# Two k projections interleaved by chunk, and v over four banks, in the opening of a gated cross-attention kernel

### What is the reference?

```python
x = x + tanh(g_xattn) * attention(layernorm(x), ctx, ctx)
x = x + tanh(g_ffn) * channel_mix(layernorm(x))

def attention(query, key, value):      # 16 heads of 64, keys within 128 of the query
    q, k, v = (heads(a @ W) for a, W in ((query, Wq), (key, Wk), (value, Wv)))
    scores = where(abs(i - j) > 128, -inf, q @ k.T / 8)
    return merge(softmax(scores) @ v) @ Wo

def channel_mix(x):
    x_prev = x shifted down by one row, zeros first
    xr, xk = mu_r * x + (1 - mu_r) * x_prev, mu_k * x + (1 - mu_k) * x_prev
    return sigmoid(xr @ W_r.T) * (square(relu(xk @ W_k.T)) @ W_v.T)
```

### What was edited?

The weight chunk of k of pair 1 is loaded and split third instead of eleventh, and x is loaded after ten chunks instead of nine. The first two k jobs run together: for each ctx chunk the three matmuls of step 0, then those of step 1, in what are the score banks. The four v tiles of batch element 0 also run chunk by chunk, into four banks; the x transposes, which stood between the v jobs, come behind all of them. The two jobs on ctx of element 1 that were in the opening (v tiles 0 and 1) stay there, reordered with q. The high part of k gets a second buffer (2 KB more), so the second one's copy doesn't wait until the first is doubled. Low parts of chunks 6 and 8 of the new order are VectorE's, 7, 9, 10 and 12 GpSimd's.

```diff
--- before.py
+++ after.py
@@ -91,14 +91,13 @@
 
 
 def startup():
-    out = [split("ctx", 0, 0), split("k", 0)] + [split("ctx", 0, d) for d in range(1, DT)]
-    out += [split("v", 0, d) for d in range(DT)]
-    out += [job("k", 0), ("stats", 0, 0), job("v", 0, 0, 0), ("stats", 0, 1), ("apply", 0, 0), split("q", 0),
-            job("v", 0, 0, 1), ("apply", 0, 1), ("stats", 0, 2), ("stats", 0, 3), split("k", 1),
-            job("x", 0, 0), job("v", 0, 0, 2), ("apply", 0, 2), ("apply", 0, 3), split("ctx", 1, 0), job("x", 0, 1),
-            job("v", 0, 0, 3), job("x", 0, 2), job("x", 0, 3), split("ctx", 1, 1), job("k", 1),
-            split("ctx", 1, 2), job("q", 0), split("ctx", 1, 3), ("stats", 1, 0), split("q", 1), ("stats", 1, 1),
-            job("v", 1, 0, 0), ("apply", 1, 0), ("stats", 1, 2), job("v", 1, 0, 1), ("apply", 1, 1), ("stats", 1, 3),
+    out = [split("ctx", 0, 0), split("k", 0), split("k", 1)] + [split("ctx", 0, d) for d in range(1, DT)]
+    out += [split("v", 0, 0), split("v", 0, 1), job("k", 0), split("v", 0, 2), job("k", 1), split("v", 0, 3)]
+    out += [("stats", 0, 0), ("stats", 0, 1), ("apply", 0, 0), ("apply", 0, 1), split("q", 0), ("stats", 0, 2), ("stats", 0, 3),
+            ("apply", 0, 2), ("apply", 0, 3), split("ctx", 1, 0), split("ctx", 1, 1), job("v", 0, 0, 0), job("v", 0, 0, 1),
+            job("v", 0, 0, 2), job("v", 0, 0, 3), job("x", 0, 0), job("x", 0, 1), job("x", 0, 2), job("x", 0, 3),
+            split("ctx", 1, 2), split("ctx", 1, 3), job("v", 1, 0, 0), ("stats", 1, 0), split("q", 1), ("stats", 1, 1),
+            job("q", 0), ("apply", 1, 0), ("stats", 1, 2), job("v", 1, 0, 1), ("apply", 1, 1), ("stats", 1, 3),
             job("q", 1), ("apply", 1, 2)]
     out += [("scores", 0, 0), job("x", 1, 0), ("apply", 1, 3), job("x", 1, 1), job("v", 1, 0, 2), ("scores", 0, 1),
             job("x", 1, 2), job("x", 1, 3), job("v", 1, 0, 3), ("scores", 0, 2)]
@@ -153,7 +152,7 @@
 FIRST_STAGE = 10
 RING = 3
 
-BY_VECTOR = [c for n, c in enumerate(CHUNKS[:15]) if n not in (6, 8, 9, 10, 12)]
+BY_VECTOR = [c for n, c in enumerate(CHUNKS[:15]) if n not in (7, 9, 10, 12)]
 BY_POOL = [c for c in CHUNKS if c not in BY_VECTOR]
 HEADS_BY_POOL = [(0, 0), (0, 1)]
 WARM_UP = 5
@@ -204,7 +203,7 @@
 
 
 START_JOBS = len([u for u in PARTS_OF_PLAN[0] if u[0] == "job"])
-BANK_OF = [n % 4 if n < START_JOBS else n % 2 for n in range(len(JOBS))]
+BANK_OF = [4, 5] + [n % 4 if n < START_JOBS else n % 2 for n in range(2, len(JOBS))]
 
 
 def weights_for(name, s):
@@ -224,7 +223,7 @@
 
     with ExitStack() as es:
         KB = 1024
-        arena_bytes = 216 * KB
+        arena_bytes = 218 * KB
         arena = es.enter_context(nc.sbuf_tensor("arena", [P, arena_bytes // 4], F32))
         del arena
         base = nc.sbuf_base - arena_bytes
@@ -278,7 +277,7 @@
         ring = at("ring", X1 + 16 * KB, [P, RING, 512])
         k_lo = at("k_lo", 207 * KB + 512, [P, 2, 2, N], F32R)
         q_parts = at("q_parts", X1 + 12 * KB, [P, 2, N], F32R)
-        k_hi = at("k_hi", X1 + 22 * KB, [P, N], F32R)
+        k_hi = [at("k_hi0", X1 + 22 * KB, [P, N], F32R), at("k_hi1", 215 * KB + 512, [P, N], F32R)]
 
         first_stage = at("first_stage", 144 * KB, [P, FIRST_STAGE, 512])
         second_x = at("second_x", 144 * KB, [P, TILES, D])
@@ -371,7 +370,7 @@
             return {"q": wq, "k": wk, "o": wo, "mk": mix_w["k"], "mr": mix_w["r"], "mv": mix_w["v"]}[kind][i]
 
         def job_bank(what):
-            return (job_ps + out_ps)[BANK_OF[JOBS.index(what)]]
+            return (job_ps + out_ps + score_ps)[BANK_OF[JOBS.index(what)]]
 
         def job_parts(what):
 
@@ -382,7 +381,7 @@
             if what[0] == "v":
                 b, _, t = what[1:]
                 return [v[b][:, t, :, a, :] for a in (HI, LO)], job_bank(what)[:, :].rearrange("p (h d) -> p h d", h=VH)
-            dst = [q_parts[:, a, :] for a in (HI, LO)] if what[0] == "q" else [k_hi[:, :], None]
+            dst = [q_parts[:, a, :] for a in (HI, LO)] if what[0] == "q" else [k_hi[what[1] % 2][:, :], None]
             return dst, job_bank(what)[:, :]
 
         def of_head(h):
@@ -437,7 +436,7 @@
                 for h in range(2):
                     for to in range(2):
                         sp.dma_start(k_twice[to * HEAD:(to + 1) * HEAD, s % 2, h, :].bitcast(F32),
-                                     k_hi[h * HEAD:(h + 1) * HEAD, :].bitcast(F32)).then_inc(k_doubled, 16)
+                                     k_hi[s % 2][h * HEAD:(h + 1) * HEAD, :].bitcast(F32)).then_inc(k_doubled, 16)
 
             def load_heads(b, t):
                 n = TILES * b + t
@@ -458,21 +457,23 @@
                              out_sb[:, s % 2, :].rearrange("p (t n) -> p t n", n=P)).then_inc(stored[s % 2], 16)
 
 
-            for c in range(9):
+            for c in range(FIRST_STAGE):
                 load_chunk(c)
             load_x(0)
-            for c in range(9, FIRST_STAGE + RING):
+            for c in range(FIRST_STAGE, FIRST_STAGE + RING):
                 load_chunk(c)
             load_x(1)
             double_k(0)
+            for c in range(FIRST_STAGE + RING, FIRST_STAGE + RING + 2):
+                load_chunk(c)
+            double_k(1)
             for n in "kr":
                 sp.dma_start(mu[n][:, :], mu_of[n]).then_inc(small_loaded, 16)
             for i, g in enumerate((g_attn, g_mix)):
                 sp.dma_start(tanh_g[:, i:i + 1], g.rearrange("(a n) -> a n", a=1).to_broadcast([P, 1])).then_inc(small_loaded, 16)
-            for c in range(FIRST_STAGE + RING, IN_START):
+            for c in range(FIRST_STAGE + RING + 2, IN_START):
                 load_chunk(c)
             stack_q(0)
-            double_k(1)
             stack_q(1)
             loads = {}
             for c in range(IN_START, len(CHUNKS)):
@@ -531,27 +532,51 @@
                     last = pe.transpose(job_bank(what)[:, d * P:(d + 1) * P], xn_tile(b, t)[:, d * P:(d + 1) * P], ident[:, :])
                 last.then_inc(job_full, 1)
 
+            def project_first_k():
+
+                for d in range(DT):
+                    for s in range(2):
+                        weights, of_ctx = ("k", s), ("ctx", 0, d)
+                        for a, c in PRODUCTS:
+                            if (a, c) == (HI, HI):
+                                pe.wait_ge(split_hi, max(CHUNKS.index(chunk) for chunk in (of_ctx, weights)) + 1)
+                            else:
+                                pe.wait_ge(*split_done(of_ctx if c == LO else weights))
+                            last = pe.matmul(job_bank(("k", s))[:, :], wqk[:, s, "qk".index("k"), a, d, :], ctxT[0][:, c, d, :],
+                                             start=d == 0 and (a, c) == (HI, HI), stop=d == DT - 1 and (a, c) == (LO, HI))
+                        if d == DT - 1:
+                            last.then_inc(job_full, 1)
+
+            def project_first_v():
+
+                for d in range(DT):
+                    pe.wait_ge(split_hi, CHUNKS.index(("v", 0, d)) + 1)
+                    for t in range(TILES):
+                        for a in (HI, LO):
+                            pe.matmul(job_bank(("v", 0, 0, t))[:, :], ctxT[0][:, a, d, t * P:(t + 1) * P], wv_p[:, HI, d, :],
+                                      start=d == 0 and a == HI, stop=False)
+                    pe.wait_ge(*split_done(("v", 0, d)))
+                    for t in range(TILES):
+                        last = pe.matmul(job_bank(("v", 0, 0, t))[:, :], ctxT[0][:, HI, d, t * P:(t + 1) * P], wv_p[:, LO, d, :],
+                                         start=False, stop=d == DT - 1)
+                        if d == DT - 1:
+                            last.then_inc(job_full, 1)
+
             def project_qk(what, half):
 
                 name, s = what
                 pair, b = STEPS[s]
                 bank = job_bank(what)
                 src = xT[b] if name == "q" else ctxT[b]
-                first = name == "k" and s == 0
                 if half != 1:
                     bank_free(what)
-                    if not first:
-                        pe.wait_ge(*split_done(weights_for(name, s)))
+                    pe.wait_ge(*split_done(weights_for(name, s)))
                     if name == "q":
                         pe.wait_ge(job_done, job_value(("x", b, TILES - 1)))
                 order = [(d, a, c) for d in range(DT) for a, c in PRODUCTS]
                 count = len(order)
                 for n in {None: range(count), 0: range(count // 2), 1: range(count // 2, count)}[half]:
                     d, a, c = order[n]
-                    if first and (a, c) == (HI, HI):
-                        pe.wait_ge(split_hi, max(CHUNKS.index(chunk) for chunk in (("ctx", b, d), weights_for(name, s))) + 1)
-                    elif first:
-                        pe.wait_ge(*split_done(("ctx", b, d) if c == LO else weights_for(name, s)))
```

(16 more changed lines are left out.)

### What did one profiled run look like?

How to read it: one execution, slowest core, us unless ns; L and a number is a source line. 1 busy time by engine, 2 the same in 40 slices (tenths; PEclk the granted TensorE clock), 3 DMA queues, 4 the chain that set the end, 5 groups by cost and what they waited for, 6 DMA issues and landing times.

```text
span 390.0 us, 6227 instructions; the slowest of 8 cores (384.7 to 390.0 us)
## 1 busy us (share of the span) xinstructions
PE 371.7 (95%) x1974; PEld 317.1 (81%) x1974; DVE 276.9 (71%) x683; ACT 234.5 (60%) x559; POOL 157.6 (40%) x218
## 2 busy tenths in 40 slices
PE   5799999999999999999999999899968999999996
PEld 4577887999989998888888988678856887888885
DVE  4586867877797777465479876758738993869724
ACT  4444467888888886545488877975635442652520
POOL 1342234265545653403244465493716635142000
PEclk9899999999999999999999999999998999999999
DMA  7954533445664465312346548544395201001102
GB/s 174 322 148 108 137 87 79 116 113 153 168 179 123 113 177 163 87 49 55 82 103 167 143 105 265 166 123 121 84 246 125 86 2 27 0 2 54 55 0 108
DMA packets 31007, 44.97 MB, mean 115 GB/s; under 512 B 4224, under 2 KB 12160, under 8 KB 30976
## 3 DMA queue, kind: packets, MB, share of 16 engines
q1 hardware_dynamic: 30976, 44.58, 42.0%
HBM read 21.76 MB, written 6.03 MB: 71 GB/s over the span
## 4 chain that ended last, share of the span: by engine, by line
PE 69%; DVE 10%; DMA 7%; ACT 5%; issue 4%; POOL 2%; SPq 1%; DVEq 0%; ACTq 0%; POOLq 0%
PE job L555 17%; PE job L569 8%; PE score L649 7%; PE out L624 7%; PE out L649 7%; PE tr L601 7%; PE job L641 5%; PE score L587 4%; PE score L590 4%; DMA heads_raw<-heads 2%; DMA first_stage<-wv 2%; PE out L569 2%; DMA heads<-out_sb 2%; DVE mixed L1010 2%; ACT probs L782 1%
## 5 line engine op out<-in xcount | busy, mean ns | idle before, releaser
L1138 POOL TENSOR_SCALAR probs<-probs,inv_sums 128x256 f32<-128x256 f32 (+1 forms) x128 | 67.4, 539 | 122.1 <-DVE inv_sums L948 122.1
L782 ACT ACTIVATE probs<-probs,neg_max 128x256 f32<-128x256 f32 (+1 forms) x128 | 70.8, 558 | 19.4 <-DVE neg_max L941 19.1
L954 DVE TENSOR_TENSOR pT<-tr,pT 128x512 fp32r<-128x512 f32 (+1 forms) x96 | 53.0, 594 | 11.8 <-ACT pT L794 10.4
L941 DVE CUSTOM_DVE_ANT_0 probs<-score,band 128x256 f32<-128x256 f32 (+1 forms) x128 | 57.0, 481 | 2.8 <-PE score L590 1.8
L555 PE MATMUL job<-ctxT,wqk 128*128 128x512 f32 x192 | 53.3, 414 | 2.1 <-ACT ctxT L768 1.1
L794 ACT ACTIVATE pT<-tr 128x512 fp32r<-128x512 f32 (+1 forms) x96 | 45.2, 520 | 16.1 <-PE tr L601 16.0
L555 PE MATMUL job<-xT,wqk 128*128 128x512 f32 x180 | 47.2, 399 | 0.0
L601 PE MATMUL tr<-ident,probs 128*128 128x128 f32 x320 | 43.7, 274 | 2.4 <-DVE pT L954 1.6
L624 PE MATMUL out<-pT,v 128*128 128x256 f32 (+3 forms) x256 | 42.4, 308 | 0.8 <-issue 0.8
L555 PEld LDWEIGHTS job<-ctxT,wqk 128*128 128x128 f32 x192 | 34.4, 193 | 9.6 <-ACT ctxT L768 1.8
L601 PEld LDWEIGHTS tr<-ident,probs 128*128 128x128 f32 x320 | 36.7, 140 | 6.2 <-DVE pT L954 2.8
(11 more groups left out here) (130 smaller groups left out, 623.8 us busy)
## 6 DMA issues: line engine op xcount, KB each, us to landing
k_twice<-k_hi SPq DMA_DIRECT2D x64, 128.0 KB, 3.0
q_stack<-q_parts SPq DMA_DIRECT2D x64, 128.0 KB, 2.3
heads<-out_sb SPq DMA_DIRECT2D x15, 256.0 KB, 3.5
ring<-wk SPq DMA_DIRECT2D x9, 256.0 KB, 3.3
ring<-wq SPq DMA_DIRECT2D x9, 256.0 KB, 2.9
x<-x SPq DMA_DIRECT2D x8, 256.0 KB, 7.5
ring<-wo SPq DMA_DIRECT2D x8, 256.0 KB, 2.9
heads_raw<-heads SPq DMA_DIRECT2D x4, 512.0 KB, 5.6
```

What stands on the lines that cost most here:

```text
L782: act.activation(probs[:, h, score_span(i)], probs[:, h, score_span(i)], ACT.Exp, bias=neg_max[:, c:c + 1], scale=-1.0, accum_out=sums[:, ...
L941: nc.vector.tensor_tensor_reduce(out=probs[:, h, score_span(i)], in0=score_ps[h][:, 0:n], in1=band[:, at_key:at_key + n], scale=-(HEAD ** ...
L954: dve.tensor_tensor(pT[:, h, LO, first:first + n, :], tr_ps[h][:, 0:n * P].rearrange("p (n m) -> p n m", m=P), pT[:, h, HI, first:first + ...
L1138: pool.tensor_scalar(probs[:, h, score_span(i)], probs[:, h, score_span(i)], inv_sums[:, c:c + 1], 1.0, ALU.mult, ALU.mult).then_inc(norme ...
```

### What were the times without the change?

| | us |
|---|---|
| median of 3 runs | 393.39 |
| lowest and highest | 392.04, 393.64 |
| the profiled execution | 392.01 |
| its span, slowest core (core 3) | 390.0 |
| spans of the 8 cores | 384.7 to 390.0 |
| PE busy | 371.7 (95%) |
| DVE busy | 276.9 (71%) |
| ACT busy | 234.5 (60%) |
| POOL busy | 157.6 (40%) |

### What did the forecast say?

TensorE, starved early, was taken to bound the opening before the first scores; lead less 1.6 us lost behind v nets 2 us on core 3, 0.3 on full-clock cores, so 393.4 - 1.4 = 392.0 us, range 389.6 to 394.3.

### What happened to the run time?

About level: a run takes 0.4% more time than it did.

| | before | after |
|---|---|---|
| median of 21 runs each, us | 393.48 | 394.86 |
| ratio, 95% interval | | 1.004 (1.0025 to 1.0056) |
| span of the slowest core of the profiled execution, us | 390.0 | 395.5 |
| start of the first scores, median of 8 cores, us | 41.7 | 43.9 |
| start of the first scores, lowest and highest core, us | 41.5, 43.2 | 43.5, 44.3 |

The changed kernel is slower by 0.4%, about 1.6 us (393.48 x 0.004), with 1.0 to 2.2 us inside the interval. The profiled execution took 397.32 us, the longest of the 21, so its whole span says little; its opening is alike on all eight cores, and the reading rests on that.

What follows compares the result with a forecast made beforehand.

Steps and rivals of the forecast that it cites:

- TensorE's start is filled, and full clock stays on core 3: Before the first scores: filled early waits put core 3 3 to 4 us ahead, a full-clock core 1.9 us.
- The second k weight pushes ctx chunk 1 to 8.4 us: Opening loads: the added early load moves ctx chunk 1 to chunk 2's landing at 8.44 us, high part ready about 9.1.
- About 2.3 us of idle time behind v, a loss of 1.6: Behind v: eight VectorE low parts in a row, then two ctx splits; TensorE idle 2.3 us against 0.7 before.
- The second k job moves forward without cost there: Opening: six matmuls before ctx chunk 1, the other 18 of both k jobs by about 13.4 us, v without starving.
- the unlikely case: Gaps at 7-9 us and behind v lower several cores' clock, low parts delay second v job: 395.5 us; slower 0.16.
- the likeliest case: Whole kernel: lead of the filled start less the loss behind v, 1.4 us faster, 392.0 us.
- Slowest core: Whole kernel: net 2 us on core 3, 0.3 on full-clock cores; most stand 1.6 us under core 3; gain 1.4.

### Why was the prediction wrong?

The forecast was 392.0 us, 1.4 us faster, in a range up to 394.3. The kernel took 394.86 against 393.48 us, slower by 0.4% (0.25 to 0.56%), outside the range and on the other side.

The main cause: filling TensorE's early waits moved its work ahead of VectorE, and VectorE's queue, with more in front of that place than before, held the PSUM banks of the four v tiles. On core 3 VectorE took up the first two v low parts at 28.2 us, 2.2 us after their inputs were ready, TensorE stood idle for 3.4 to 4.2 us on every core, and the lead was lost and 2.2 us more: the first scores started at 43.9 instead of 41.7 us. With the low parts of v ahead of two applies and the ctx splits listed earlier, and nothing changed on TensorE, the time from the end of the four v tiles to the first scores fell from 18.9 to 16.4 us, and with three ctx low parts given to GpSimd as well to 16.0, and the scores started at 41.0 us (six cores at undisturbed clock). The loss of the opening is so accounted for; that the time of the slowest core comes back with it is not shown (1.0017 of the kernel before, interval 0.9985 to 1.0049).

The rows of core 1 that the points use, first of the kernel before, then of the changed one:

```profile
30.41 2.88 PE L555 MATMUL out<-xT,wqk 128*128 128x512 f32 x12
...
41.65 0.40 PE L587 MATMUL score<-k_twice,q_stack 128*128 128x256 f32 x2
```

```profile
24.38 0.61 PE L560 MATMUL job<-wv_parts,ctxT 128*128 128x512 f32 x2
28.39 1.97 PE L532 MATMUL out<-ident,first_xn 128*128 128x128 f32 x8 [3.40 <-DVE v L949]
...
31.71 4.31 PE L594 MATMUL out<-wv_parts,ctxT 128*128 128x512 f32 x12
...
44.04 0.40 PE L612 MATMUL score<-k_twice,q_stack 128*128 128x256 f32 x2
```

Point by point:

- **TensorE's start is filled, and full clock stays on core 3.** Right, and undersized. On core 1, 48 products and 16 transposes stand between the end of v (24.99 us) and the first scores; at the rates of the kernel before, 11.2 us for 48 products and 0.4 for each of four x tiles, that is 12.8 us, so without a stop the scores would have begun at 37.8, not 41.65: a lead of 3.9 us. The forecast booked the 0.7 us of idle time of the kernel before on the other side; without it the lead is 3.2 us, where 1.9 was estimated for a full-clock core.
- **The second k weight pushes ctx chunk 1 to 8.4 us.** It was converted at 7.67 us on core 3; a small error on the safe side.
- **About 2.3 us of idle time behind v, a loss of 1.6.** This is the step that failed. It counted eight low parts and two ctx splits from the end of v, as if VectorE were free at that time. VectorE was not: the two k low parts (1.39 us each) stood ahead of layer norm where one had stood before, and it began at 18.2 us instead of 16.1, and two of the four applies took 1.5 us instead of 0.54. On core 1 what was given back is 3.4 us of idle time, 1.7 in the transposes (3.3 us for 1.6) and 1.3 in the next v job (4.15 us for 2.8), 6.4 in all. 3.9 less 6.4 is a loss of 2.5 us; 44.04 less 41.65 is 2.4. Counted as the forecast did, against the 0.7 us of the kernel before, the loss behind v is 5.7 us and not 1.6. With the v low parts early in VectorE's queue and three ctx low parts on GpSimd, the stops were 1.7 to 2.6 us: the 2.3 us were about right for a VectorE that is ready, and the premise was what failed.
- **The second k job moves forward without cost there.** It was left out of the sum that this job had been the cover for the splits of the second ctx. With the paired k alone, v and x as before, the first scores started 2.1 us later than before and the kernel was slower by 0.3% (0.1 to 0.5%), with a stop of 1.75 us in the v job on the second ctx. Part of the 2.1 us is clock, which fell on four cores; on two that kept it and had only this stop the scores came at 42.0 us.
- **The clock falls only in the unlikely case.** It fell on all eight cores, to half (1.2 GHz) for some 3 to 7 us around and after the gap. The fall of the clock and the chain of low parts had both been named as the way to a slower kernel; in the likeliest case they were missing. It is not the main cause: with 13 spare matmuls in the gap the clock stayed at 1.00 and the first scores still came at 43.4 us, only 0.5 sooner; measured from the end of v it was 1.0 (17.9 for 18.9 us), so 5.1 of the 6.1 us above the 12.8 stay at full clock. The Trainium skill, page "TensorE: Matmul & The Clock Gate", section "What's actually happening", says that the throttled state is the default and activity releases it; the traces agree, granted 0.50 behind 3.4 us of idleness, 1.00 where the same time was filled.
- **Slowest core.** The forecast took most of its gain from core 3, whose clock had dropped to 0.70 in one profiled execution. In the changed kernel every core starts its scores later, by 1.1 us on core 3 and 1.8 to 2.6 on the others, so the whole chip moves and not one core.

Still open: how the 2.5 us that the order of the list gave behind v divide between v's banks and earlier ctx loads. With v's low parts moved ahead but the first ctx low part moved back, the time from the end of v grew to 20.7 us, so the first alone is not enough. Open too is why the kernel with the new order and the three ctx low parts on GpSimd, whose mean core span is 0.4 us shorter than that of the kernel before (a difference that may be noise), is not shown to be faster on its slowest core.

### What carries over to other kernels?

When work of the limiting engine is moved into its early waits, draw the queue of the engine that empties its banks at the new time, with everything that the move puts in front; the lead is worth only what that queue can follow. Ask also what the moved job had been covering where it stood: here the second k had run while loads and splits of the next operand were finished. And before the order of a list shared by all engines is changed, follow each entry to the load slots that it frees.

### What did the runs show of the hardware that was not expected?

Two of VectorE's four applies (SBUF to SBUF, 128x512) took 1.50 and 1.48 us on core 3 of the changed kernel, and within 0.01 us of that on every other core; the others took 0.54. On core 3 each of the long ones starts 0.06 us after a subtraction on GpSimd, as GpSimd's timeline on that core shows, and ends 0.3 us after it:

```profile
21.41 1.28 POOL L1155 TENSOR_TENSOR wqk<-ring,wqk 128x512 fp32r<-128x512 f32 x1
...
26.05 1.26 POOL L1155 TENSOR_TENSOR ctxT<-ring,ctxT 128x512 fp32r<-128x512 f32 x1
```

The Trainium skill, page "SBUF — State Buffer", section "SBUF: two separate sides", says that VectorE and GpSimd share one pair of ports as an exclusive lock, which a VectorE instruction takes in a two-port mode or with two SBUF inputs, and which whichever started first holds for the whole instruction. The trace agrees: the apply that came second ends only when the GpSimd instruction is over. Where a GpSimd operation lies thus cost VectorE about 1 us twice in the stretch that mattered.

The clock did not follow the longest stop alone. With the v low parts and the ctx splits earlier in the list and no low part moved to GpSimd, the stops behind v were about 1.0 and 0.8 us on all of cores 1, 2, 6 and 7; the granted clock from 30 to 40 us was 0.79 on core 1 and 0.87 on core 7, and 1.00 on cores 2 and 6. What told them apart was not found.
